# One attention block unrolled: masks added by matmuls, maxima taken over pairs of banks, all first-layer maps in row half 0

## The chip, the cores and the metric

One core of a Trainium2 chip runs the whole program in one launch. The metric is the time on the device in microseconds. Before the change it is 2570.03 us, the median of three runs (2569.72 to 2571.52).

## The reference, cut to what matters

Two causal attentions over 2 sequences of 1024 tokens are computed from the same normalised input, then a gated feed-forward layer. The first attention is differential: 32 heads of dimension 16, two score maps for each head, and 4 heads share one pair of keys.

```python
B, S, H = hidden_states.shape                     # 2, 1024, 512
s1 = jnp.einsum('bhqd,bhkd->bhqk', q1, k1) * scale + causal
s2 = jnp.einsum('bhqd,bhkd->bhqk', q2, k2) * scale + causal
a1 = jax.nn.softmax(s1.astype(jnp.float32), axis=-1).astype(q1.dtype)
a2 = jax.nn.softmax(s2.astype(jnp.float32), axis=-1).astype(q1.dtype)
aw = a1 - lam_full * a2
attn = jnp.einsum('bhqk,bhkd->bhqd', aw, v) * (1.0 - LAMBDA_INIT)
...
# second attention: 16 heads of dimension 32
scores = jnp.einsum('bhqd,bhkd->bhqk', q, k) / np.sqrt(HD).astype(np.float32)
scores = jnp.where(causal, scores, jnp.finfo(scores.dtype).min)
probs = jax.nn.softmax(scores, axis=-1)
out = jnp.einsum('bhqk,bkhd->bqhd', probs, v).reshape(b, s, d)
```

## The kernel before

The attention block goes through 40 groups of four maps: 32 groups for the first layer, 8 for the second. The high and low parts of each q and k are stacked along the rows of the array, so that one matmul sums the products of the parts. For each group the scores are computed twice: once by rows of queries, in 12 pieces for each map, of which VectorE takes the row maxima (adding a mask tile in the same instruction), and once transposed, with the negated maxima as two more rows of the stack, for ScalarE's exponentials. In the transposed scores the diagonal blocks get their mask by a bf16 matmul of an identity with a tile of -1e30. The products with the values follow three steps behind, in four column strips of the array. TensorE mixes the transposed scores of the running group with the pieces of the next one. Seven rounds of four groups run in a hardware loop, the last three are written out.

Of the kernel before, what the change touches and what calls it, by code (L numbers as in the profile page):

```python
# [24 lines left out]
F32 = mybir.dt.float32  # L25
# [5 lines left out]
P = 128  # L31
# [139 lines left out]
def project_block(nc, ins, scr, w0, w1, wp, v0, v1, ident, xin, x_loaded):  # L171

    with ExitStack() as ctx:
# [468 lines left out]
        def _(pool):  # L642
# [30 lines left out]
            with pool.Fori(0, NCH - 1) as ch:  # L673
# [12 lines left out]
NP = len(PIECES)  # L686

# [5 lines left out]
TURNS = 3  # L693
PROBS = 3
EARLY = 28
LAG = 3
SECOND_MAX_ROW = len(PASSES) * D1
BANKS = 3


APART = 2000
FP32R_LEAST = 256

PARTS = MAPS + 1
# [8 lines left out]
def piece_stream():  # L713

    work = [0]
    for k in range(NS):
        s, old = (k + LAG) % NS, (k + 1) % NS
        diagonal = P if s in DIAGONAL else 0
        work += [work[-1] + (m + 1) * (max(columns(s), FP32R_LEAST) + diagonal) for m in range(MAPS)]
        work[-1] += 2 * columns(old)  # L720
        work.append(work[-1] + 2 * columns(old))
    order = [(EARLY + n) % (MAPS * NP) for n in range(MAPS * NP)]
    maxima = [0]
    for n in order:
        maxima.append(maxima[-1] + 64 + PIECES[n % NP][2])
    return [sum(m * work[-1] < w * maxima[-1] for m in maxima[:-1]) if w else 0 for w in work]


STREAM = piece_stream()

COMPLETE = next(p for p in range(NS * PARTS) if STREAM[p + 1] >= MAPS * NP - EARLY)
ROWS_AT, ROWS_READ_AT = COMPLETE + 8, COMPLETE + 9
OUT0_AT, OUT1_AT = 4 * PARTS, NS * PARTS - 2


class Layer:


    def __init__(self, first_round, groups, d, combos, own_keys, scale, differential, q_scr, k_scr, v, out):
        self.first_round = first_round  # L740
        self.rounds = groups // RING
        self.d = d
        self.combos = combos
        self.kmaps = MAPS if own_keys else 1
        self.scale = scale
        self.differential = differential
        self.max_row = len(combos) * d
        self.loads = 2 * len(combos) + 1
        self.q_scr, self.k_scr, self.v, self.out = q_scr, k_scr, v, out


def attention_block(nc, layers, zero_rows, neg_lambda, ident):

    LAST = layers[1].first_round + layers[1].rounds - 1
    groups = (LAST + 1) * RING

    def layer_at(rnd):

        return layers[1] if isinstance(rnd, int) and rnd >= layers[1].first_round else layers[0]

    def loads_through(rnd):  # L770

        before = 16 * layers[0].loads * layers[1].first_round if layer_at(rnd) is layers[1] else 0
        return (rnd - layer_at(rnd).first_round) * (16 * layer_at(rnd).loads) + 16 * layer_at(rnd).loads + before

    def result_of(i, u):

        if layer_at(i) is layers[0]:
            return i * (RING // 2) + u // 2
        return layers[1].first_round * (RING // 2) + (i - layers[1].first_round) * RING + u

    with ExitStack() as ctx:
# [11 lines left out]
        mask = sb("mask", [P, HALF + P])  # L793
        ident_b = sb("ident_b", [P, P], BF16)
        future = sb("future", [P, P], BF16)
        vst = sb("v_stack", [P, 2, MAPS, QB, 32])
        tops = sb("tops", [P, 2, MAPS, QB])
        pair = sb("pair", [P, 2, MAPS, QB // 2, 2])
        ntop = sb("neg_top", [P, 2, MAPS, QB])
        ntop_r = sb("neg_top_hi", [P, MAPS, QB], F32R)  # L800
# [7 lines left out]
        ps_s = psum("scores", [P, BANKS, HALF])  # L808
        ps_t = psum("scores_t", [P, BANKS, HALF])
        ps_o = psum("out", [P, HALF])  # L810
        ps_x = psum("turn", [P, HALF])

        loaded = [sem(f"loaded{u}") for u in range(RING)]
        q_pad = sem("q_pad")
        k_pad = sem("k_pad")
        k_ones = sem("k_ones")
        maps_pad = sem("maps_pad")
        mask_zero = sem("mask_zero")
        mask_ready = sem("mask_ready")
        v_zeroed = sem("v_zeroed")  # L820
        v_ready = sem("v_ready")
        scored = sem("scored")
        topped = sem("topped")
        top_step = sem("top_step")
        tops_split = sem("tops_split")
        turned = sem("turned")
        turn_read = sem("turn_read")
# [4 lines left out]
        future_ready = sem("future_ready")  # L832
# [3 lines left out]
        prod_done = sem("prod_done")  # L836
        stored = [sem(f"stored{c}") for c in range(2)]
        divided = sem("divided")
# [3 lines left out]
        PIECES_G = MAPS * NP  # L842

        def iterate(eng, body):
# [4 lines left out]
            for i in range(layers[0].rounds - 1, LAST):  # L849
                for u in range(RING):  # L850
                    body(i, u, RING)
            for u in range(RING):
                body(LAST, u, RING - 1 - u)

        def after(i, u, n):

            return i * RING + (u + n), (u + n) % RING, i + (u + n) // RING

        def scored_step(i, u, k, ahead):

            if k + LAG < NS:
                return i, u, k + LAG
            return (*after(i, u, 1)[:0:-1], k + LAG - NS) if ahead else None

        def summed_step(i, u, k, ahead):

            if k + 1 < NS:
                return i, u, k + 1
            return (*after(i, u, 1)[:0:-1], 0) if ahead else None

        def pieces_of(p, ahead):

            first, last = EARLY + STREAM[p], EARLY + STREAM[p + 1]
            return (range(first, min(last, PIECES_G)) if ahead else (),
                    range(max(first - PIECES_G, 0), max(last - PIECES_G, 0)) if ahead > 1 else ())

        def prologue_pieces(n):

            bounds = [0] + [EARLY - (LAG * MAPS - k) * 14 // (LAG * MAPS) for k in range(LAG * MAPS + 1)]
            return range(bounds[n], bounds[n + 1])  # L880

        @block.sync
        def _(sp):
            def load(rnd, u, first_load=False):
                lay = layer_at(rnd)
                rows = MAPS * lay.d
                g = (rnd - lay.first_round) * RING + u
                pairs = rnd * (RING // 2) + u // 2
                for n, (a, c) in enumerate(lay.combos):
                    at = slice(n * lay.d, (n + 1) * lay.d)  # L890
                    if lay.differential:
                        q_src = lay.q_scr[bass.ds(pairs * rows, rows), u % 2, a, :]
                        k_src = lay.k_scr[bass.ds(pairs * lay.d, lay.d), u % 2, c, :]
                    else:
                        q_src = lay.q_scr[bass.ds(g * rows, rows), a, :]
                        k_src = lay.k_scr[bass.ds(g * rows, rows), c, :]
                    sp.dma_start(f32(qst[at, u]), q_src.rearrange("(m d) n -> d m n", m=MAPS)).then_inc(loaded[u], 16)
                    sp.dma_start(f32(kst[at, u, 0:lay.kmaps]), k_src.rearrange("(m d) n -> d m n", m=lay.kmaps)).then_inc(loaded[u], 16)
                if first_load:

                    sp.wait_ge(q_pad, u + 1)
                sp.dma_start(f32(qst[lay.max_row:lay.max_row + 2, u]), zero_rows).then_inc(loaded[u], 16)

            def set_rows(g, slot, lay):

                sp.wait_ge(rows_read, g + 1)
                sp.nop(nofuse=True)
                for a in range(2):
                    row = f32(qst[lay.max_row + a:lay.max_row + a + 1, slot])
                    sp.dma_start(row.rearrange("o m (i n) -> o (m i) n", n=P),  # L910
                                 mrow[a * 32:a * 32 + 32]).then_inc(rows_set, 16)

            def store(i, u, c):

                n, lay = result_of(i, u), layer_at(i)
                sp.wait_ge(divided, 2 * n + c + 1)
                sp.nop(nofuse=True)
                if lay.differential:

                    b = i // (NKV // (RING // 2))  # L920
                    dst = lay.out.rearrange("p t k e -> p (t k) e")[:, bass.ds(b * (QB * NKV - NKV) + n + c * (QB // 2 * NKV),
                                                                         QB // 2, NKV), :]
                else:
                    g = (i - lay.first_round) * RING + u
                    dst = lay.out[:, bass.ds(g * QB + c * (QB // 2), QB // 2), :]
                sp.dma_start(dst, result[:, c]).then_inc(stored[c], 16)

            def body(i, u, ahead):
                stores = u % 2 or not layer_at(i).differential
                if stores:  # L930
                    store(i, u, 0)
# [8 lines left out]
                if stores:  # L940
                    store(i, u, 1)
# [964 lines left out]
```

## Time and profile before

| what | before |
|---|---|
| time, median of three | 2570.03 us |
| span of the profiled execution | 2569.6 us |
| PE busy | 2373.1 us (92%), 13448 matmuls |
| DVE busy | 1732.6 us (67%), 5053 instructions |
| ACT busy | 1108.4 us (43%), 2380 instructions |
| maxima (L1117) | 1920 x 573 ns, and 1280 accumulator reads of 141 ns |
| score pieces (L968) | 1920 matmuls, 740.9 us busy |
| transposed scores (L1003) | 1920 matmuls, 672.1 us busy |
| their masks (L1009) | 1280 matmuls of 128 columns, 296.9 us busy |
| products with the values (L1027) | 3840 matmuls, 410.5 us busy |
| feed-forward matmul of 512 columns (L1614) | 1536 matmuls, 365.4 us busy |

The products with the values run from 458.6 to 1918 us of the span. PE is TensorE, DVE VectorE, ACT ScalarE; PEld is TensorE's loading of weights, which overlaps its matmuls. Matmuls are pipelined, so a PE that shows busy is not one at its peak. PEclk is the granted share of the full clock, 2.4 GHz.

### The profile page before, as it was taken

Reading aid. Unit: us, or ns where it says so; the run is one execution under the profiler, and the core shown is the slowest. Engines: PE = TensorE matmul, PEld = TensorE weight load, DVE = VectorE, ACT = ScalarE, POOL = GpSimd, SP = SyncE. Lnnn points to the kernel's source line nnn. Section 1 sums busy time; section 2 is a strip of 40 time slices with the busy share of each in tenths; the row PEclk is TensorE's granted clock in tenths of the full one; section 3 lists DMA queues with packets and bytes.
Section 4 is the critical chain, followed back from the end, with each engine's and each line's share of the span. In section 5 each row is a group of like instructions: output and inputs, shape, how many; then the busy total and the mean of one; then the engine's idle time right before and its main releaser. Section 6 shows DMA issues by size and latency. Waiting matters only on the chain. (4 is left out here: it accounts for less than half of the span.)

```text
span 2569.6 us, 55416 instructions
## 1 busy us (share of the span) xinstructions
PE 2373.1 (92%) x13448; PEld 1546.4 (60%) x13448; DVE 1732.6 (67%) x5053; ACT 1108.4 (43%) x2380; POOL 298.6 (12%) x240
## 2 busy tenths in 40 slices
PE   3779786999999999999999999999988799999999
PEld 3667663554555555454555555555547588888887
DVE  4877776887878878787887888888823544444443
ACT  3334320665656656565665666666661210111110
POOL 1543347000000000000000000000000111111111
PEclk9899895999999999999999999999998899999999
DMA  4344447133233233233323334455007200000001
GB/s 161 148 172 154 165 156 110 25 47 40 37 50 47 37 38 49 36 42 50 44 35 42 49 54 86 101 108 110 9 26 299 58 25 25 24 24 24 24 1 66
DMA packets 93819, 179.73 MB, mean 70 GB/s; under 512 B 27698, under 2 KB 40498, under 8 KB 92466
## 3 DMA queue, kind: packets, MB, share of 16 engines
q1 hardware_dynamic: 93524, 176.20, 30.3%
q8 instruction: 135, 2.21, 0.4%
q14 instruction: 160, 1.31, 0.2%
HBM read 113.48 MB, written 60.85 MB: 68 GB/s over the span
## 5 line engine op out<-in xcount | busy, mean ns | idle before, releaser
L1117 DVE CUSTOM_DVE_ANT_0 att_scores<-att_scores,att_mask 128x512 f32<-128x512 f32 (+3 forms) x1920 | 1055.0, 573 | 291.2 <-PE att_scores L968 261.3
L1074 ACT ACTIVATE att_probs<-att_scores_t 128x512 f32<-128x512 f32 (+3 forms) x1920 | 844.9, 491 | 528.5 <-PE att_scores_t L1009 365.5
L968 PE MATMUL att_scores<-att_k_stack,att_q_stack 128*128 128x512 f32 (+2 forms) x1920 | 740.9, 412 | 20.2 <-DMA att_q_stack<-zero_rows_scratch 15.8
L1003 PE MATMUL att_scores_t<-att_q_stack,att_k_stack 128*128 128x512 f32 (+2 forms) x1920 | 672.1, 390 | 35.8 <-issue 30.6
L968 PEld LDWEIGHTS att_scores<-att_k_stack,att_q_stack 128*128 128x128 f32 x1920 | 364.0, 198 | 303.2 <-issue 292.4
L1003 PEld LDWEIGHTS att_scores_t<-att_q_stack,att_k_stack 128*128 128x128 f32 x1920 | 368.8, 194 | 150.1 <-issue 130.0
L1027 PE MATMUL att_out<-att_probs,att_v_stack 128*32 128x512 f32 (+3 forms) x3840 | 410.5, 500 | 0.0
L1614 PE MATMUL ps_gate_up<-ht_all,win 128*128 128x512 f32 x1536 | 365.4, 390 | 15.9 <-DVE win L1690 15.9
L1614 PEld LDWEIGHTS ps_gate_up<-ht_all,win 128*128 128x128 f32 x1536 | 289.5, 189 | 76.4 <-issue 16.2
L1009 PE MATMUL att_scores_t<-att_future,att_ident_b 128*128 128x128 bf16 x1280 | 296.9, 232 | 0.0
L1668 ACT ACTIVATE gate_tanh<-ps_gate_up 128x512 f32<-128x512 f32 x64 | 38.3, 598 | 471.5 <-PE ps_gate_up L1614 471.5
L1699 DVE SCALAR_TENSOR_TENSOR gate<-gate_tanh,ps_gate_up 128x512 f32<-128x512 f32 x64 | 44.0, 687 | 274.2 <-ACT gate_tanh L1668 274.2
L1009 PEld LDWEIGHTS att_scores_t<-att_future,att_ident_b 128*128 128x128 bf16 x1280 | 124.0, 97 | 157.5 <-issue 107.8
L1117 DVE DVE_READ_ACCUMULATOR2_ANT att_pair<- 128x1 f32 x1280 | 180.2, 141 | 0.0
L1632 PE MATMUL ps_down<-wdown,gate_up_parts 128*128 128x512 f32 x768 | 179.1, 389 | 0.0
L1248 POOL COPY att_v_stack<-v 128x136 f32 (+2 forms) x40 | 15.1, 378 | 1404.2 <-PE att_out L1027 1403.6
L1632 PEld LDWEIGHTS ps_down<-wdown,gate_up_parts 128*128 128x128 f32 x768 | 144.1, 188 | 29.9
L1741 POOL TENSOR_TENSOR gate_up_parts<-gate_up,gate_up_parts 128x512 fp32r<-128x512 f32 x64 | 82.9, 1295 | 480.3 <-DVE gate_up_parts L1707 480.3
L1027 PEld LDWEIGHTS att_out<-att_probs,att_v_stack 128*32 128x32 f32 x3840 | 76.2, 108 | 103.1 <-issue 87.8
L340 PE MATMUL pj<-x1t,w 128*128 128x512 f32 x384 | 101.9, 428 | 34.3 <-DVE ht L552 29.4
L340 PE MATMUL pj<-xnt,w 128*128 128x512 f32 x480 | 116.1, 400 | 10.5 <-ACT q_raw L433 6.2
L340 PEld LDWEIGHTS pj<-x1t,w 128*128 128x128 f32 x384 | 78.6, 207 | 55.7 <-issue 36.7
(136 smaller groups left out, 1700.1 us busy)
## 6 DMA issues: line engine op xcount, KB each, us to landing
att_q_stack<-q_parts SPq DMA_DIRECT2D x128, 256.0 KB
q_parts<-q_parts SPq DMA_DIRECT2D x48, 512.0 KB, 2.7
k_parts<-q_parts SPq DMA_DIRECT2D x24, 512.0 KB, 3.0
att_q_stack<-q_parts SPq DMA_DIRECT2D x24, 512.0 KB
att_k_stack<-k_parts SPq DMA_DIRECT2D x24, 512.0 KB
h_parts<-ht SPq DMA_DIRECT2D x16, 512.0 KB, 3.3
att_k_stack<-k_parts SPq DMA_DIRECT2D x128, 64.0 KB
ht_all<-h_parts SPq DMA_DIRECT2D x2, 4096.0 KB, 22.8
```

The lines of the kernel that those rows point to most:

```text
L340: mm = nc.tensor.matmul(pj[:, u % 2, :], w[:, a, k, col:col + P], xt[:, c, k, :], start=(k == 0 and n == 0), stop=(k == KT - 1 and n == 2))
L968: nc.tensor.matmul(ps_s[:, n % BANKS, 0:width], qst[:, slot, m, r * P:(r + 1) * P], kst[:, slot, m % lay.kmaps, k0:k0 + width], start=True ...
L1003: mm = nc.tensor.matmul(ps_t[:, n % BANKS, start:HALF], kst[:, u, m % lay.kmaps, j * P:(j + 1) * P], qst[:, u, m, c * HALF + start:(c + 1) ...
L1009: mm = nc.tensor.matmul(ps_t[:, n % BANKS, lo:lo + P], ident_b[:], future[:], start=False, stop=True)
L1027: mm = nc.tensor.matmul(ps_o[32 * m:32 * m + 32, lo:HALF], vst[:, u % 2, m % lay.kmaps, j, :], probs[:, s % PROBS, m, lo:HALF], start=(j = ...
L1074: nc.scalar.activation(probs[:, s % PROBS, m, lo:HALF], ps_t[:, n % BANKS, lo:HALF], ACT.Exp, scale=layer_at(i).scale).then_inc(exped, 1)
L1117: nc.vector.tensor_tensor_reduce(out=ps_s[:, n % BANKS, 0:keys], in0=ps_s[:, n % BANKS, 0:keys], in1=zeros, scale=1.0, scalar=-3e38, op0=A ...
L1614: mm = nc.tensor.matmul(ps_g[:, f, w], win[:, slot, a, w, k, at], ht[:, x, k, cols], start=(k == 0 and n == 0), stop=last and w == 1)
L1632: mm = nc.tensor.matmul(ps_y[:, t], gp[:, c % 2, a, f, t * P:(t + 1) * P], wdown[:, slot, x, f, :], start=(f == 0 and n == 0), stop=(f == ...
L1668: nc.scalar.activation(th[:, f], ps_g[:, f, 0], ACT.Tanh, scale=0.5).then_inc(gate_tanh, 1)
L1699: nc.vector.scalar_tensor_tensor(gate[:, f], th[:, f], 1.0, ps_g[:, f, 0], ALU.add, ALU.mult).then_inc(gate_step, 1)
L1741: nc.gpsimd.tensor_tensor(gp[:, c % 2, LO, f], gu[:, f], f32(gp[:, c % 2, HI, f]), ALU.subtract).then_inc(gp_ready, 1)
```

## The change

The hardware loop is gone and all 40 groups are written out, with constant semaphore values and without the nops behind the waits. The maxima are taken by one reduction over two banks, the pieces of two maps, without a mask tile; TensorE adds the mask into the diagonal pieces by bf16 matmuls. In the first layer an identity and a mask cut into two halves of 64 rows are used, so that each mask, also that of the transposed scores, takes two matmuls, all in rows 0 to 63. The first layer's stack has three products of 16 rows and two rows of maxima (50 rows) in place of four and two (66). The pieces are in another order, four banks in two slots hold them and the transposed outputs, and the padding of the stacks is gone. `tiles` is 1 in both layers.

```diff
-PIECES = tuple(piece for i, keys in enumerate(range(P, S + P, P)) for piece in
-               ([(i, 0, keys)] if keys <= HALF else
-                [(i, 0, min(HALF, keys - 2 * P)), (i, min(HALF, keys - 2 * P), max(keys - HALF, 2 * P))]))
+PIECES = ((3, 0, 512), (1, 0, 256), (5, 0, 512), (4, 384, 256), (6, 0, 512), (5, 512, 256),
+          (7, 0, 512), (2, 0, 384), (7, 512, 512), (4, 0, 384), (6, 512, 384), (0, 0, 128))
...
+SLOTS = 2
 BANKS = 3
...
-            with eng.Fori(0, layers[0].rounds - 1) as i:
-                for u in range(RING):
-                    body(i, u, RING)
...
-                    pe.wait_ge(topped, g * PIECES_G + n + 1)
-                    pe.nop(nofuse=True)
-                    width = max(keys, FP32R_LEAST)
-                    nc.tensor.matmul(ps_s[:, n % BANKS, 0:width], qst[:, slot, m, r * P:(r + 1) * P],
-                                     kst[:, slot, m % lay.kmaps, k0:k0 + width],
-                                     start=True, stop=True).then_inc(scored, 1)
...
+            def scores(g, n):
...
+                bank = free_slot()
+                width = max(keys, FP32R_LEAST)
+                lo = keys - P
+                for h in range(2):
...
+                        m = 2 * h + j
+                        q = qst[0:lay.top_row, u, m, r * P:(r + 1) * P]
+                        k = kst[0:lay.top_row, u, m % lay.kmaps, k0:k0 + width]
+                    mm = nc.tensor.matmul(ps_s[:, bank + h, 0:width], q, k, start=True, stop=not diagonal)
+                if diagonal and lay.differential:
+                    for h in range(2):
+                        for a in range(2):
+                            mm = nc.tensor.matmul(ps_s[:, bank + h, lo:keys], ident_h[:, a], mask_h[:, a],
+                                                  start=False, stop=a == 1)
+                elif diagonal:
+                    for h in range(2):
+                        mm = nc.tensor.matmul(ps_s[:, bank + h, lo:keys], ident_b[:], mask_b[:], start=False, stop=True)
+                mm.then_inc(filled, 1)
...
+            def scores_t(g, s, j):
...
+                for h in range(2):
+                    n = UNITS_T * g + MAPS * s + 2 * j + h
...
+                    if n >= BANKS:
+                        pe.wait_ge(exped, n - BANKS + 1)
+                    mm = nc.tensor.matmul(ps_t[:, n % BANKS, start:HALF], k, q, start=True, stop=s not in DIAGONAL)
...
+                for h in range(2):
+                    n = UNITS_T * g + MAPS * s + 2 * j + h
+                    if lay.differential:
+                        nc.tensor.matmul(ps_t[:, n % BANKS, lo:lo + P], ident_h[:, 0], future_h[:, 0], start=False, stop=False)
+                        nc.tensor.matmul(ps_t[:, n % BANKS, lo:lo + P], ident_h[:, 1], future_h[:, 1],
+                                         start=False, stop=True).then_inc(scored_t, 1)
...
-                    nc.vector.tensor_tensor_reduce(out=ps_s[:, n % BANKS, 0:keys], in0=ps_s[:, n % BANKS, 0:keys], in1=zeros,
-                                                   scale=1.0, scalar=-3e38, op0=ALU.add, op1=ALU.max,
-                                                   accum_out=top).then_inc(topped, 1)
...
+            def maxima(g, n):
+                (j, piece), par = unit_of(n), g % 2
+                r, k0, keys = PIECES[piece]
+                at = r if k0 == 0 else QB + r - QB // 2
+                bank = next_bank()
+                nc.vector.tensor_reduce(tops[:, par, j::PAIRS, at], ps_s[:, bank:bank + 2, 0:keys], AX.X, ALU.max,
+                                        negate=True).then_inc(freed, 1)
...
-                Layer(0, 2 * B * NKV, D0, ((HI, HI), (HI, LO), (LO, HI), (LO, LO)), False, 1.0 / math.sqrt(D0), True,
-                      scr["q0"], scr["k0"], v0, attn_dram),
...
+                Layer(0, 2 * B * NKV, D0, 1, 1, 1.0 / math.sqrt(D0), True, scr["q0"], scr["k0"], v0, attn_dram),
```

## Rows read from the trace of the kernel before

**Rows 1.** Busy time by stretch: PE, PEld, DVE, ACT, POOL (instructions), PEclk, DMA share, GB/s.
```profile
1200.00:1400.00 200.00, 188.97 (x1210) 102.62 (x1202) 152.96 (x549) 114.63 (x259) 1.83 (x6) 0.97 0.34 44
...
1700.00:1800.00 100.00, 99.53 (x658) 53.40 (x656) 81.61 (x296) 61.46 (x140) 2.01 (x3) 1.00 0.51 105
```

**Rows 2.** Waits from 1000 to 1400 us: total us, times, longest us.
```profile
ACT att_probs L1074 <- PE att_scores_t L1009: 108.1, 101, 7.8
DVE att_scores L1117 <- PE att_scores L968: 76.5, 137, 5.9
...
PE att_scores_t L1003 <- issue: 15.6, 3, 5.3
...
PE att_scores_t L1003 <- ACT att_probs L1074: 0.5, 3, 0.2
```

**Rows 3.** Timeline around 1204 us: start us, length us, engine, line, operation.
```profile
1204.04 0.23 PE L1009 MATMUL att_scores_t<-att_future,att_ident_b 128*128 128x128 bf16 x1
...
1204.34 0.23 PE L1009 MATMUL att_scores_t<-att_future,att_ident_b 128*128 128x128 bf16 x1
```

More of the change, by code:

```diff
@@ L710, in columns @@
     return HALF - max(0, P * j - HALF * c)
[L713 to L726, printed above, removed]
@@ L729, with diagonal_piece, __init__ @@
[L729 to L733, printed above, removed]
+def diagonal_piece(n):
+    r, k0, keys = PIECES[n]
+    return k0 + keys == P * (r + 1)
 class Layer:
-    def __init__(self, first_round, groups, d, combos, own_keys, scale, differential, q_scr, k_scr, v, out):
-        self.first_round = first_round
-        self.rounds = groups // RING
+    def __init__(self, first, groups, d, tiles, kmaps, scale, differential, q_scr, k_scr, v, out):
+        self.first = first
+        self.groups = groups
@@ L742, in __init__, with attention_block, layer_of, constant_rows @@
         self.d = d
-        self.combos = combos
-        self.kmaps = MAPS if own_keys else 1
+        self.tiles = tiles
+        self.kmaps = kmaps
         self.scale = scale
         self.differential = differential
-        self.max_row = len(combos) * d
-        self.loads = 2 * len(combos) + 1
+        self.top_row = len(PASSES) * d
         self.q_scr, self.k_scr, self.v, self.out = q_scr, k_scr, v, out
[L752 to L779, printed above, removed]
+def attention_block(nc, layers, ones_rows, neg_lambda, ident):
+    GROUPS = layers[1].first + layers[1].groups
+    def layer_of(g):
+        return layers[1] if g >= layers[1].first else layers[0]
+    def constant_rows(g):
+        lay = layer_of(g)
+        return 1 if g - lay.first < RING else 0
+    def loads_of(g):
+        return 2 * len(PASSES) * layer_of(g).tiles + constant_rows(g)
+    def loads_through(g):
+        return 16 * sum(loads_of(n) for n in range(g % RING, g + 1, RING))
+    def rows_through(g):
+        return 16 * sum(2 * layer_of(n).tiles for n in range(g + 1))
+    def result_of(g):
+        return g // 2 if layer_of(g) is layers[0] else layers[1].first // 2 + g - layers[1].first
@@ L855, in after @@
[L855 to L875, printed above, removed]
@@ L877, in prologue_pieces, with unit_of, scored_step, summed_step @@
-        def prologue_pieces(n):
-            bounds = [0] + [EARLY - (LAG * MAPS - k) * 14 // (LAG * MAPS) for k in range(LAG * MAPS + 1)]
-            return range(bounds[n], bounds[n + 1])
+        def unit_of(n):
+            return n // NP, n % NP
+        def scored_step(g, k):
+            g1, s = (g, k + LAG) if k + LAG < NS else (g + 1, k + LAG - NS)
+            return (g1, s) if g1 < GROUPS else None
+        def summed_step(g, k):
+            g1, s = (g, k + 1) if k + 1 < NS else (g + 1, 0)
+            return (g1, s) if g1 < GROUPS else None
@@ L882, in _, with unit_at @@
+        def unit_at(g, q):
+            g1, n = (g + 1, EARLY + q) if EARLY + q < UNITS_G else (g + 2, EARLY + q - UNITS_G)
+            return (g1, n) if g1 < GROUPS else None
         @block.sync
         def _(sp):
[L884 to L902, printed above, removed]
@@ L904, in set_rows, with load @@
-            def set_rows(g, slot, lay):
-                sp.wait_ge(rows_read, g + 1)
[L907 to L915, printed above, removed]
+            def load(g):
+                lay, u = layer_of(g), g % RING
+                for h in range(lay.tiles):
+                    base = P // 2 * h
+                    for n, (a, c) in enumerate(PASSES):
+                        at = slice(base + n * lay.d, base + (n + 1) * lay.d)
+                        if lay.differential:
+                            pair, s = g // 2, g % 2
+                            maps = MAPS // lay.tiles
+                            q0 = (pair * MAPS + h * maps) * lay.d
+                            q_src = lay.q_scr[q0:q0 + maps * lay.d, s, a, :]
+                            k_src = lay.k_scr[pair * lay.d:(pair + 1) * lay.d, s, c, :]
+                        else:
+                            maps = MAPS
+                            q0 = (g - lay.first) * MAPS * lay.d
+                            q_src = lay.q_scr[q0:q0 + maps * lay.d, a, :]
+                            k_src = lay.k_scr[q0:q0 + maps * lay.d, c, :]
+                        sp.dma_start(f32(qst[at, u, 0:maps]),
+                                     q_src.rearrange("(m d) n -> d m n", m=maps)).then_inc(loaded[u], 16)
+                        sp.dma_start(f32(kst[at, u, 0:lay.kmaps]),
+                                     k_src.rearrange("(m d) n -> d m n", m=lay.kmaps)).then_inc(loaded[u], 16)
+                    if constant_rows(g):
+                        top = base + lay.top_row
+                        sp.dma_start(f32(kst[top:top + 2, u, 0:lay.kmaps]),
+                                     ones_rows[:, 0:lay.kmaps]).then_inc(loaded[u], 16)
@@ new lines, in set_rows @@
+            def set_rows(g):
+                lay, u = layer_of(g), g % RING
+                maps = MAPS // lay.tiles
+                sp.wait_ge(rows_read, g + 1)
+                for h in range(lay.tiles):
+                    for a in range(2):
+                        top = P // 2 * h + lay.top_row + a
+                        row = f32(qst[top:top + 1, u, 0:maps])
+                        src = a * MAPS * QB + h * maps * QB
+                        sp.dma_start(row.rearrange("o m (i n) -> o (m i) n", n=P),
+                                     mrow[src:src + maps * QB]).then_inc(rows_set, 16)
@@ L947, in _ @@
+            load(2)
+            load(3)
+            set_rows(0)
+            for g in range(GROUPS):
+                store(g, 0)
+                if g + 1 < GROUPS:
+                    set_rows(g + 1)
+                if g + RING < GROUPS:
+                    sp.wait_ge(scored_t, UNITS_T * (g + 1))
+                    load(g + RING)
+                store(g, 1)
             for c in range(2):
-                sp.wait_ge(stored[c], 16 * result_of(LAST, RING - 1) + 32)
+                sp.wait_ge(stored[c], 16 * (result_of(GROUPS - 1) + 1))
@@ L1012, in pv @@
[L1012 to L1015 removed]
+                    mm = nc.tensor.transpose(ps_s[:, bank, q * P:(q + 1) * P], osb[:, c, q * P:(q + 1) * P], ident[:])
+                mm.then_inc(filled, 1)
+            def scores_t(g, s, j):
+                lay, u = layer_of(g), g % RING
+                c, jk = STEPS[s]
+                start = HALF - max(columns(s), FP32R_LEAST)
+                keys, cols = slice(jk * P, (jk + 1) * P), slice(c * HALF + start, (c + 1) * HALF)
+                if s == 0 and j == 0:
+                    pe.wait_ge(rows_set, rows_through(g))
+                for h in range(2):
+                    n = UNITS_T * g + MAPS * s + 2 * j + h
+                    if lay.tiles == 2:
+                        at = slice(P // 2 * h, P // 2 * h + lay.top_row + 2)
+                        k, q = kst[at, u, 0, keys], qst[at, u, j, cols]
+                    else:
+                        m = 2 * h + j
+                        k, q = kst[0:lay.top_row + 2, u, m % lay.kmaps, keys], qst[0:lay.top_row + 2, u, m, cols]
+                    if n >= BANKS:
+                        pe.wait_ge(exped, n - BANKS + 1)
+                    mm = nc.tensor.matmul(ps_t[:, n % BANKS, start:HALF], k, q, start=True, stop=s not in DIAGONAL)
+                    if s not in DIAGONAL:
+                        mm.then_inc(scored_t, 1)
+                if s not in DIAGONAL:
+                    return
+                lo = HALF - columns(s)
+                for h in range(2):
+                    n = UNITS_T * g + MAPS * s + 2 * j + h
+                    if lay.differential:
+                        nc.tensor.matmul(ps_t[:, n % BANKS, lo:lo + P], ident_h[:, 0], future_h[:, 0], start=False, stop=False)
+                        nc.tensor.matmul(ps_t[:, n % BANKS, lo:lo + P], ident_h[:, 1], future_h[:, 1],
+                                         start=False, stop=True).then_inc(scored_t, 1)
+                    else:
+                        nc.tensor.matmul(ps_t[:, n % BANKS, lo:lo + P], ident_b[:], future_b[:],
+                                         start=False, stop=True).then_inc(scored_t, 1)
@@ L1016, in pv @@
+            def pv(g, s):
+                lay = layer_of(g)
                 c, j = STEPS[s]
                 lo = HALF - columns(s)
-                pe.wait_ge(exped, UNITS_T * g + MAPS * (s + 1) + BANKS + APART)
-                pe.nop(nofuse=True)
+                pe.wait_ge(exped, UNITS_T * g + MAPS * (s + 1))
                 if s == 0:
                     pe.wait_ge(v_ready, g + 1)
-                    pe.nop(nofuse=True)
-                if j == ORDER[c][0] and not first:
+                if j == ORDER[c][0] and 2 * g + c > 0:
@@ L1051, in _ @@
-            pe.wait_ge(future_ready, 2)
-            pieces(0, 0, 0, range(PIECES_G), ones=1)
-            turn_rows(0, None)
-            pieces(0, 0, 1, prologue_pieces(0), ones=RING)
-            for n in range(LAG * MAPS):
-                scores_t(0, 0, n // MAPS, n % MAPS)
-                pieces(0, 0, 1, prologue_pieces(n + 1))
-            pv(0, 0, 0, first=True)
-            iterate(pe, body)
+                    step, old = scored_step(g, k), summed_step(g, k)
+                    for n in range(PER_STEP):
+                        if step:
+                            scores_t(*step, n)
+                        if k == NS - 1 and n == PER_STEP - 1:
+                            turn_out(g, 1)
+                        unit = unit_at(g, PER_STEP * k + n)
+                        if unit:
+                            scores(*unit)
@@ new lines, in body @@
+                    if k == ROWS_STEP and g + 1 < GROUPS:
+                        turn_rows(g + 1)
+                    if old:
+                        pv(*old)
+                    if k == OUT0_STEP:
+                        turn_out(g, 0)
+            pe.wait_ge(halves_ready, 96)
+            for n in range(UNITS_G):
+                scores(0, n)
+            turn_rows(0)
+            for n in range(EARLY - PAIRS * LAG):
+                scores(1, n)
+            for n in range(PAIRS * LAG):
+                scores_t(0, n // PAIRS, n % PAIRS)
+                scores(1, EARLY - PAIRS * LAG + n)
@@ new lines, in _, with next_bank @@
+            entry = 0
+            def next_bank():
+                nonlocal entry
+                dve.wait_ge(filled, entry + 1)
+                bank = 2 * (entry % SLOTS)
+                entry += 1
+                return bank
+            def maxima(g, n):
[5 more added lines that the diff above has]
+                                        negate=True).then_inc(freed, 1)
@@ new lines, in read_rows, with turned, cols @@
+            def read_rows(g):
+                bank = next_bank()
+                if g:
+                    dve.wait_ge(rows_set, rows_through(g - 1))
+                nc.vector.tensor_copy(mrow[0:2 * MAPS * QB], ps_s[0:2 * MAPS * QB, bank, 0:P]).then_inc(rows_read, 1)
+                dve.wait_ge(rows_read, g + 1)
+                dve.sem_inc(freed, 1)
+            def turned(bank):
+                return ps_s[:, bank].rearrange("p (q e) -> p q e", e=32)
+            def cols(t):
+                return t.rearrange("p b (m d) -> p (b m) d", d=D0)
@@ new lines, in reciprocals, with divide @@
+            def reciprocals(g, c):
+                bank = next_bank()
+                nc.vector.reciprocal(rec[:, c], turned(bank)[:, :, D0]).then_inc(rec_done, 1)
+                return bank
+            def divide(g, c, bank):
+                differential = layer_of(g).differential
+                over = rec[:, c].rearrange("p (q o) -> p q o", o=1).broadcast_to([P, HALF // 32, D0])
+                dve.wait_ge(rec_done, 2 * g + c + 1)
+                if not differential and result_of(g):
+                    dve.wait_ge(stored[c], 16 * result_of(g))
+                part = result[:, c] if not differential else prod[:] if g % 2 else kept[:, c]
+                nc.vector.tensor_tensor(cols(part), turned(bank)[:, :, 0:D0], over, ALU.mult).then_inc(scaled, 1)
+                dve.wait_ge(scaled, 2 * g + c + 1)
+                dve.sem_inc(freed, 1)
+                if not differential:
@@ L1198, in _, with body @@
-            maxima(0, 0, 0, range(PIECES_G))
-            for stage in range(4):
-                split_tops(0, 0, stage)
-            read_rows(0, 0, first=True)
-            maxima(0, 0, 1, range(EARLY))
-            iterate(dve, body)
-            dve.wait_ge(turn_read, TURNS * groups)
+            def body(g):
+                for k in range(NS):
+                    for n in range(PER_STEP):
+                        if k == NS - 1 and n == PER_STEP - 1:
+                            divide(g, 1, reciprocals(g, 1))
+                            difference(g, 1)
+                        unit = unit_at(g, PER_STEP * k + n)
+                        if unit:
+                            maxima(*unit)
+                    if k == ROWS_STEP and g + 1 < GROUPS:
+                        read_rows(g + 1)
+                    if k == OUT0_STEP:
+                        count = entry
+                        bank = reciprocals(g, 0)
+                        if g + 1 < GROUPS:
+                            least_of_pieces(g + 1, count)
+                        divide(g, 0, bank)
+                        if g + 1 < GROUPS:
+                            high_tops(g + 1)
+                        difference(g, 0)
+                        if g + 1 < GROUPS:
+                            low_tops(g + 1)
@@ L1272 @@
+            copy_values(0)
+            for g in range(1, GROUPS):
+                copy_values(g)
 FG = 256
```

408 lines of the change are left out of this document (133 added, 275 removed).

## The prediction

> In the attention stage the kernel is bound by TensorE. It shows PE busy for 99.53 of 100 us in the part without a hardware loop [rows 1], VectorE and ScalarE wait for its scores, and it hardly waits for them [rows 2]. VectorE, busy 0.82 of the time, is second. So the halving of the maxima's instructions, from 48 reductions with a mask tile and their accumulator reads to 24 plain reductions a group, frees an engine that is already waiting.
>
> The masks move onto TensorE. In each of the 32 first-layer groups the 8 diagonal pieces of each of 4 maps get two 128-column bf16 matmuls (64), and the 32 masks of the transposed scores become 64: 96 more. The second layer's 8 groups get 32 more each. A pair of 384 and 128 columns repeats every 0.30 us [rows 3]: 512 columns take 0.213 us at 2.4 GHz, so 0.085 us is overhead of the two. One mask more costs 0.053 us for its columns and, I estimate, some 0.015 us more. That is 96 x 0.068 = 6.5 us a group, 209 us in the first layer, and 17 us in the second. Using one row half does not shorten a matmul, whose time goes by columns.
>
> The loop goes away. Its return shows as three stalls of TensorE, 15.6 us in 400 us [rows 2], and the clock dips with it, 0.97 against 1.00 [rows 1]: by instruction counts (1210 in 200 us against 658 in 100) the looped groups run some 6% longer, about 2 us in each of 28 groups, 60 us back. I take another 10 us for the nops and for VectorE's rare hold on the banks. Sum: 2570 + 209 + 17 - 60 - 10 = 2726 us.
>
> The strongest way to the other side is that the overheads are those of waits and nops, not of the array, and that masks in one row half run nearly hidden: then the loop's 60 us and 2 us a group remain as gains, and the time is about 2480 us.
>
> I predict 2725 us, between 2630 and 2800; faster 0.10, within 0.2% 0.02, slower 0.88.

## The result, and the profile after

The changed kernel takes 3700.16 us (median of 4 runs, 3691.35 to 3714.48) against 2569.88 us before: 1.4394 times as long, 95% interval 1.4375 to 1.4412. The prediction was 2725 us, slower but at most 2800 us.

The page of the kernel after: the busy line of each engine, then from the 40 slices PE, VectorE and the granted clock, then the groups that answer to those of before.

```profile
span 3689.5 us, 43273 instructions
...
PE 3510.7 (95%) x16776; PEld 2276.4 (62%) x16776; DVE 1553.4 (42%) x2132; ACT 1101.8 (30%) x2380; POOL 255.0 (7%) x217
...
PE   5878699999999999999999999999999987999999
...
DVE  5787433333333333333333333333356634434343
...
PEclk9988655555555555555555555555589998999999
...
L1105 DVE TENSOR_REDUCE att_neg_tops<-att_scores 128x2 f32<-128x1024 f32 x960 | 913.8, 959 | 1508.1 <-PE att_scores L955 812.4
...
L995 PE MATMUL att_scores_t<-att_q_stack,att_k_stack 50*128 50x512 f32 (+5 forms) x1920 | 880.6, 552 | 4.7 <-ACT att_probs L1068 4.7
L951 PE MATMUL att_scores<-att_k_stack,att_q_stack 48*128 48x512 f32 (+5 forms) x1920 | 848.1, 538 | 32.5 <-DMA att_future_halves<-att_future_b 24.8
...
L1022 PE MATMUL att_out<-att_probs,att_v_stack 128*32 128x512 f32 (+3 forms) x3840 | 651.0, 767 | 0.0
...
L955 PE MATMUL att_scores<-att_mask_halves,att_ident_halves 64*128 64x128 bf16 x2048 | 331.2, 315 | 0.0
```

The line to read first is PEclk. From the sixth slice to the twenty-ninth it stands at 5, half of full speed, while PE is busy in every one of these slices. VectorE did what it was meant to: 960 reductions, 913.8 us, in place of 1920 and their accumulator reads. But it sits idle for 1508.1 us before them, mostly waiting for TensorE. The products with the values (L1022), which the change did not touch, grew from 500 to 767 ns each. An instruction that the change left alone and that still gets slower points at the clock, not at the work.

Busy time by stretch of the same kernel, columns as in the rows of before; the first-layer part, the turn between the layers, the second layer.

```profile
1600.00:1800.00 200.00, 200.00 (x916) 117.17 (x909) 69.54 (x87) 61.28 (x138) 0.91 (x3) 0.50 0.13 18
...
2690.00:2700.00 10.00, 10.00 (x49) 4.92 (x48) 2.99 (x4) 2.98 (x7) 0.00 (x0) 0.56 0.31 75
2700.00:2710.00 10.00, 10.00 (x76) 5.55 (x79) 5.30 (x7) 5.24 (x13) 0.67 (x1) 1.00 1.05 205
...
2900.00:3000.00 100.00, 96.60 (x699) 55.03 (x699) 61.33 (x86) 57.69 (x134) 2.00 (x3) 1.00 0.13 29
```

PEclk is 0.50 (1.2 GHz) through the first layer and 1.00 (2.4 GHz) from 2700 us, with no idle time in between. The second layer's score pieces, over 96 rows, run from about 2687 us; the transposed scores are still the first layer's then (50 rows, until about 2742 us). GpSimd copies the values once for each group, so its copies mark the groups.

The timeline of GpSimd after: two first-layer groups, two second-layer groups.

```profile
1625.99 0.30 POOL L1219 COPY att_v_stack<-v 128x136 f32<-128x136 f32 x1 [71.98 <-PE att_out L1022]
1698.28 0.30 POOL L1219 COPY att_v_stack<-v 128x136 f32<-128x136 f32 x1 [71.98 <-PE att_out L1022]
...
2863.00 0.67 POOL L1219 COPY att_v_stack<-v 128x544 f32<-128x544 f32 x1 [37.18 <-PE att_out L1022]
2900.85 0.67 POOL L1219 COPY att_v_stack<-v 128x544 f32<-128x544 f32 x1 [37.18 <-PE att_out L1022]
```

The same view before the change: the return of the loop, an ordinary group, and two written-out groups of the second layer.

```profile
1052.90 0.30 POOL L1248 COPY att_v_stack<-v 128x136 f32 x1 [35.38 <-PE att_out L1027]
1096.19 0.31 POOL L1248 COPY att_v_stack<-v 128x136 f32 x1 [42.99 <-PE att_out L1027]
1131.70 0.31 POOL L1248 COPY att_v_stack<-v 128x136 f32 x1 [35.21 <-PE att_out L1027]
...
1753.22 0.67 POOL L1248 COPY att_v_stack<-v 128x544 f32<-128x544 f32 x1 [34.79 <-PE att_out L1027]
1789.18 0.67 POOL L1248 COPY att_v_stack<-v 128x544 f32<-128x544 f32 x1 [35.29 <-PE att_out L1027]
```

A first-layer group takes 72.3 us after (1698.28 - 1625.99). Before, it took 37.7 us on average in the loop (the same point of the round comes again after 150.66 us, four groups) and about 35.5 us written out. A second-layer group takes 37.85 us, against about 35.5 before. From the copy for group 2 to the copy for group 32 there lie 2164.9 us after and 1119.1 us before: 1046 of the 1120 us between the two profiled spans arise there.

The timeline of TensorE and of its weight loads after, one unit of transposed scores with its masks.

```profile
1606.49 1.01 PE L995 MATMUL att_scores_t<-att_q_stack,att_k_stack 50*128 50x384 f32 x2
...
1607.30 0.33 PE L1004 MATMUL att_scores_t<-att_future_halves,att_ident_halves 64*128 64x128 bf16 x1
...
1607.43 0.31 PE L1005 MATMUL att_scores_t<-att_future_halves,att_ident_halves 64*128 64x128 bf16 x1
...
1607.53 0.31 PE L1004 MATMUL att_scores_t<-att_future_halves,att_ident_halves 64*128 64x128 bf16 x1
...
1607.64 0.31 PE L1005 MATMUL att_scores_t<-att_future_halves,att_ident_halves 64*128 64x128 bf16 x1
```

The masks begin 0.10 to 0.13 us apart, which is 128 columns at 1.2 GHz (0.107 us). TensorE isn't waiting between them; it is running at half speed.

### The profile page after: what moved, and what is told of

Read it like the earlier page. It is cut to its first block and busy times, and to the rows that moved or that the text cites. A ratio compares the mean times of both kernels' runs of the same rounds, so it can differ in the third digit from the quotient of the medians.

```text
span 3689.5 us, 43273 instructions
## 1 busy us (share of the span) xinstructions
PE 3510.7 (95%) x16776; PEld 2276.4 (62%) x16776; DVE 1553.4 (42%) x2132; ACT 1101.8 (30%) x2380; POOL 255.0 (7%) x217
## 5 line engine op out<-in xcount | busy, mean ns | idle before, releaser
L1105 DVE TENSOR_REDUCE att_neg_tops<-att_scores 128x2 f32<-128x1024 f32 x960 | 913.8, 959 | 1508.1 <-PE att_scores L955 812.4
L995 PE MATMUL att_scores_t<-att_q_stack,att_k_stack 50*128 50x512 f32 (+5 forms) x1920 | 880.6, 552 | 4.7 <-ACT att_probs L1068 4.7
L951 PE MATMUL att_scores<-att_k_stack,att_q_stack 48*128 48x512 f32 (+5 forms) x1920 | 848.1, 538 | 32.5 <-DMA att_future_halves<-att_future_b 24.8
L995 PEld LDWEIGHTS att_scores_t<-att_q_stack,att_k_stack 50*128 50x128 f32 (+1 forms) x1920 | 479.9, 290 | 569.2 <-issue 469.1
L1022 PE MATMUL att_out<-att_probs,att_v_stack 128*32 128x512 f32 (+3 forms) x3840 | 651.0, 767 | 0.0
L951 PEld LDWEIGHTS att_scores<-att_k_stack,att_q_stack 48*128 48x128 f32 (+1 forms) x1920 | 509.7, 303 | 109.7 <-DMA att_future_halves<-att_future_b 25.0
L955 PE MATMUL att_scores<-att_mask_halves,att_ident_halves 64*128 64x128 bf16 x2048 | 331.2, 315 | 0.0
L955 PEld LDWEIGHTS att_scores<-att_mask_halves,att_ident_halves 64*128 64x128 bf16 x2048 | 196.1, 146 | 131.7 <-issue 106.8
L1004 PE MATMUL att_scores_t<-att_future_halves,att_ident_halves 64*128 64x128 bf16 x1024 | 273.4, 316 | 0.0
L1005 PE MATMUL att_scores_t<-att_future_halves,att_ident_halves 64*128 64x128 bf16 x1024 | 265.3, 308 | 0.0
L1004 PEld LDWEIGHTS att_scores_t<-att_future_halves,att_ident_halves 64*128 64x128 bf16 x1024 | 139.7, 144 | 129.7 <-issue 105.1
L1624 ACT ACTIVATE gate_tanh<-ps_gate_up 128x512 f32<-128x512 f32 x64 | 38.3, 598 | 471.9 <-PE ps_gate_up L1570 471.9
L1022 PEld LDWEIGHTS att_out<-att_probs,att_v_stack 128*32 128x32 f32 x3840 | 91.8, 132 | 103.8 <-ACT att_probs L1068 52.4
L1005 PEld LDWEIGHTS att_scores_t<-att_future_halves,att_ident_halves 64*128 64x128 bf16 x1024 | 147.6, 144 | 0.0
```

What stands on the lines that cost most here:

```text
L951: mm = nc.tensor.matmul(ps_s[:, bank + h, 0:width], q, k, start=True, stop=not diagonal)
L955: mm = nc.tensor.matmul(ps_s[:, bank + h, lo:keys], ident_h[:, a], mask_h[:, a], start=False, stop=a == 1)
L995: mm = nc.tensor.matmul(ps_t[:, n % BANKS, start:HALF], k, q, start=True, stop=s not in DIAGONAL)
L1004: nc.tensor.matmul(ps_t[:, n % BANKS, lo:lo + P], ident_h[:, 0], future_h[:, 0], start=False, stop=False)
L1005: nc.tensor.matmul(ps_t[:, n % BANKS, lo:lo + P], ident_h[:, 1], future_h[:, 1], start=False, stop=True).then_inc(scored_t, 1)
L1022: mm = nc.tensor.matmul(ps_o[32 * m:32 * m + 32, lo:HALF], vst[:, g % 2, m % lay.kmaps, j, :], probs[:, s % PROBS, m, lo:HALF], start=(j = ...
```

## The experiments

The theory: the half clock is due to the first layer's matmuls lying in one half of the array's rows. The rivals: the many short mask matmuls, or the writing out and pairing of the work.

### All rows for the scores, masks still cut

The first-layer score matmuls span 128 rows, zeros above the stack, as before the change. The cut masks stay.

```diff
+        self.score_rows, self.t_rows = (128, 128) if differential else (self.top_row, self.top_row + 2)
...
-                        q = qst[0:lay.top_row, u, m, r * P:(r + 1) * P]
-                        k = kst[0:lay.top_row, u, m % lay.kmaps, k0:k0 + width]
+                        q = qst[0:lay.score_rows, u, m, r * P:(r + 1) * P]
+                        k = kst[0:lay.score_rows, u, m % lay.kmaps, k0:k0 + width]
...
-                        k, q = kst[0:lay.top_row + 2, u, m % lay.kmaps, keys], qst[0:lay.top_row + 2, u, m, cols]
+                        k, q = kst[0:lay.t_rows, u, m % lay.kmaps, keys], qst[0:lay.t_rows, u, m, cols]
```

It also zeroes the stacks once, and the two rows of maxima in q before each reuse.

> The changed kernel, with one thing undone: the first layer's score matmuls and transposed score matmuls span all 128 rows again, the rows above the stack filled with zeros; the masks stay cut into halves of 64 rows. Theory (the clock of TensorE fell because the first layer's matmuls lie in one row half): the granted clock in the first layer returns from 0.50 to about 1.0, a group takes about 38 to 42 us in place of 72.3, and the kernel about 2650 to 2750 us. First rival (the many short mask matmuls hold the clock down): it stays at 0.50 and the time at 3700 us. Second rival (writing the loop out, or the order of the work in pairs, did it): likewise 3700 us.

Measured: 2867.05 us, 1.1147 times the kernel before (1.1123 to 1.1171). Busy time by stretch:

```profile
1000.00:1200.00 200.00, 200.00 (x1454) 110.74 (x1452) 110.94 (x149) 96.28 (x220) 1.22 (x4) 1.00 0.18 26
```

The clock is 1.00 and the masks are the same in number and form, so they were not what held it down, nor was the unrolling or the pairing. A group takes 45.3 us, 3 us more than expected, and the kernel 117 us more than the range given; the kernel with whole masks, two sections below, shows where the 3 us of a group go.

### Whole masks, scores still in the half

```diff
-                if diagonal and lay.differential:
+                if diagonal and lay.differential and False:
...
-                    if lay.differential:
+                    if lay.differential and False:
                         nc.tensor.matmul(ps_t[:, n % BANKS, lo:lo + P], ident_h[:, 0], future_h[:, 0], start=False, stop=False)
```

The first-layer masks take the branch of the second layer: one 128-row matmul each.

> The changed kernel, with the first layer's masks as one 128-row matmul each, as in the second layer, and the stacks still in 48 and 50 rows. Theory (row half): the long matmuls still lie in one half, the clock stays at 0.50; 64 fewer mask matmuls a group at 0.10 to 0.11 us each, as the half clock shows them, save 6.8 us in each of 32 groups, so about 3480 us. Rival (the half-row masks hold the clock down): the clock goes to 1.0 and the time under 2700 us.

Measured: 3673.39 us, one run. Busy time by stretch:

```profile
1000.00:1200.00 200.00, 200.00 (x741) 95.59 (x739) 70.67 (x95) 60.95 (x139) 0.92 (x3) 0.50 0.13 18
```

The clock stays at 0.50, although the 64 mask matmuls of each group (and the products with the values, as in every kernel) span all rows. The 6.8 us a group that I expected for 64 fewer matmuls came out as 0.4 us (71.9 against 72.3). The expectation left out what it costs to change between matmuls in the half and matmuls over all rows. With whole masks each group makes 32 such changes there and back; at the 0.2 us that the next section reads for one, they would take back 6.4 us. That is an estimate, and no run separates it. The time lies 193 us above the expected 3480 us.

### All rows and whole masks

Both edits together.

> Both at once: the first layer's scores over all 128 rows with zeros above the stack, and its masks as one 128-row matmul each. Theory (row half): nothing is left in the half, the clock is 1.0 and the group costs about what the second layer's costs, 37.9 us, so about 2580 to 2610 us; the difference to the run with cut masks is the price of the 64 added masks at full clock, 3.4 to 4.5 us a group, 110 to 145 us. Rival (unrolling or pairing did it): the clock stays at 0.50, over 3400 us.

Measured: 2622.49 us, 1.0198 times the kernel before (1.0181 to 1.0215), clock 1.00, and 12 us above the range given. That is 245 us less than with cut masks, 7.4 us a first-layer group (37.9 against 45.3) and not 3.4 to 4.5. Busy time by stretch:

```profile
1000.00:1200.00 200.00, 193.60 (x1406) 111.26 (x1405) 129.14 (x175) 114.16 (x265) 1.53 (x5) 1.00 0.21 31
```

The timelines show one unit of transposed scores, 384 columns for each of two maps, with its masks, up to the next score matmul. With cut masks and all rows:

```profile
1604.05 0.62 PE L1005 MATMUL att_scores_t<-att_q_stack,att_k_stack 128*128 128x384 f32 x2
...
1604.60 0.23 PE L1014 MATMUL att_scores_t<-att_future_halves,att_ident_halves 64*128 64x128 bf16 x1
...
1604.78 0.22 PE L1015 MATMUL att_scores_t<-att_future_halves,att_ident_halves 64*128 64x128 bf16 x1
...
1604.93 0.73 PE L961 MATMUL att_scores<-att_k_stack,att_q_stack 128*128 128x512 f32 x2
```

With whole masks and all rows:

```profile
1604.39 0.62 PE L1005 MATMUL att_scores_t<-att_q_stack,att_k_stack 128*128 128x384 f32 x2
...
1604.85 0.29 PE L1018 MATMUL att_scores_t<-att_future_b,att_ident_b 128*128 128x128 bf16 x2
...
1604.95 0.71 PE L961 MATMUL att_scores<-att_k_stack,att_q_stack 128*128 128x512 f32 x2
```

The unit takes 0.88 us with cut masks and 0.56 us with whole ones. Two more matmuls of 128 columns are 0.11 us of the 0.32 us; the rest lies at the two borders: 0.55 against 0.46 us from the scores to the first mask, 0.15 us from the last cut mask to the next scores. This fits what the Trainium skill says in TensorEngine Tiling (Array Packing), section Key Properties, that changing the tiling mode drains the engine. The page gives no time; here going there and back costs some 0.2 us in this unit. Over a whole group it comes out lower: of the 7.4 us, 3.4 us are the columns of 64 masks at 2.4 GHz, and the other 4.0 us over 32 changes there and back are 0.12 us each.

### The kernel before, with its stack in one row half

The kernel before the change, loop, maxima and masks untouched. Its first-layer stack has three products and two rows of maxima in rows 0 to 49, and its score matmuls span these rows.

```diff
-        self.max_row = len(combos) * d
+        self.max_row = 32 if differential else len(combos) * d
+        self.rows = 50 if differential else P
...
-                    nc.tensor.matmul(ps_s[:, n % BANKS, 0:width], qst[:, slot, m, r * P:(r + 1) * P],
-                                     kst[:, slot, m % lay.kmaps, k0:k0 + width],
+                    nc.tensor.matmul(ps_s[:, n % BANKS, 0:width], qst[0:lay.rows, slot, m, r * P:(r + 1) * P],
+                                     kst[0:lay.rows, slot, m % lay.kmaps, k0:k0 + width],
...
-                Layer(0, 2 * B * NKV, D0, ((HI, HI), (HI, LO), (LO, HI), (LO, LO)), False, 1.0 / math.sqrt(D0), True,
+                Layer(0, 2 * B * NKV, D0, PASSES, False, 1.0 / math.sqrt(D0), True,
```

The transposed scores are cut in the same way.

> The kernel before the change, with its loop, its maxima and its masks as they were, and only the first layer's stack moved into rows 0 to 49 (three products in place of four), its score matmuls spanning these 50 rows. Theory (row half): this alone takes the clock of the first layer from 0.97 towards 0.50 and its groups from 37.7 to some 65 to 70 us, so about 3450 to 3600 us. Its masks span 128 rows, so a clock that falls only in part would show that the share of the array's rows in use counts. Rivals (masks, pairing, unrolling): about 2570 us, the clock as before.

Measured: 3657.65 us, one run. Busy time by stretch:

```profile
1000.00:1200.00 200.00, 198.99 (x654) 90.55 (x657) 88.31 (x300) 69.57 (x142) 0.91 (x3) 0.52 0.13 19
```

The stack in one row half, with nothing else of the change, brings 1088 us. That it sums three products in place of four is not the reason: the two kernels above that sum three over all rows ran at 1.00. The 0.52 is not a steady level. Here, with the masks over 128 rows, the clock rose now and then for a few us and fell back to 0.50 (from 1100 to 1120 us its mean was 0.59). The time lies 58 us above the range given: a group took 71.7 us on average, not 65 to 70.

### 66 rows in place of 128

From the kernel with all rows and whole masks, with one number changed.

```diff
-        self.score_rows, self.t_rows = (128, 128) if differential else (self.top_row, self.top_row + 2)
+        self.score_rows, self.t_rows = (66, 66) if differential else (self.top_row, self.top_row + 2)
```

> The kernel with full-row scores and whole masks (2622.49 us, clock 1.00 in the first layer) with one number changed: the first layer's score matmuls span 66 rows in place of 128, the stack's 50 and 16 of zeros, just over the half. Theory A (what matters is whether a matmul is confined to one half of the rows): the clock stays at 1.0 and the time at about 2620 us. Theory B (what matters is how many rows a matmul spans, zeros or not): 66 is near the 50 that ran at 0.50 and far from the 98 that ran at 1.00 in the second layer, so the clock falls to 0.50 in the first layer and the time goes to about 3600 to 3680 us.

Measured: 2647.14 us, one run. Busy time by stretch, early and in the middle of the first layer:

```profile
480.00:520.00 40.00, 40.00 (x202) 22.84 (x205) 19.60 (x26) 17.57 (x39) 0.00 (x0) 0.65 0.07 12
520.00:540.00 20.00, 19.66 (x147) 11.47 (x140) 12.59 (x17) 11.75 (x30) 0.30 (x1) 1.00 0.27 32
540.00:560.00 20.00, 19.00 (x115) 10.26 (x114) 10.68 (x18) 9.11 (x21) 0.00 (x0) 0.83 0.13 24
...
1000.00:1200.00 200.00, 192.95 (x1395) 110.65 (x1394) 128.54 (x178) 113.24 (x262) 1.52 (x5) 1.00 0.22 31
```

Theory A holds in the main: 66 rows, just over the half and 16 of them zeros, keep the full clock in most of the stage. But they are not as good as 128. Of the 25 us to the 128-row kernel 18 lie at the start, where the clock rises later (the copy for group 2 comes at 523.68 against 505.62 us). The other 7 us come from two stretches in which the clock fell to 0.50 for a few us and rose again: the first is the 0.83 between 540 and 560 us, the second lies between 1300 and 1320 us (0.82 and 0.83 in its two halves). The group around each took 41.1 us in place of about 38. The kernel with 128 rows shows no such fall in its first layer once the clock has risen. So, as far as one run tells, the number of rows spanned still counts a little above 64.

### Eight groups with all rows, then the half

The first run's kernel, with all rows only for groups 0 to 7.

```diff
-                        q = qst[0:lay.score_rows, u, m, r * P:(r + 1) * P]
-                        k = kst[0:lay.score_rows, u, m % lay.kmaps, k0:k0 + width]
+                        q = qst[0:lay.score_rows if g < 8 else lay.top_row, u, m, r * P:(r + 1) * P]
+                        k = kst[0:lay.score_rows if g < 8 else lay.top_row, u, m % lay.kmaps, k0:k0 + width]
```

The transposed scores are cut in the same way.

> The kernel with full-row scores and cut masks (2867.05 us, first-layer groups of 45.3 us at clock 1.00), in which only the first 8 of the 32 first-layer groups span 128 rows and the other 24 go back to 48 and 50 rows, as in the change. It asks whether work in one row half lets the full clock fall, or only never lifts it after the idle start of the stage. Theory A (it can't hold the clock): the clock is 1.0 in the first groups and falls back to 0.50 when the half-row groups begin; 24 groups at 72.3 us and 8 at about 45: about 3480 us. Theory B (it only fails to lift it): the clock stays at 1.0 to the end of the stage, the half-row groups take 40 to 43 us, and the kernel some 2750 to 2820 us.

Measured: 3454.32 us, one run. Busy time by stretch:

```profile
800.00:810.00 10.00, 10.00 (x79) 5.40 (x77) 6.43 (x8) 4.99 (x12) 0.00 (x0) 1.00 0.00 1
...
830.00:840.00 10.00, 10.00 (x79) 5.30 (x78) 6.22 (x6) 5.82 (x12) 0.00 (x0) 1.00 0.41 57
...
850.00:860.00 10.00, 10.00 (x79) 6.05 (x72) 6.71 (x8) 6.18 (x14) 0.00 (x0) 1.00 0.00 0
860.00:870.00 10.00, 9.66 (x80) 5.73 (x79) 6.30 (x12) 4.96 (x12) 0.00 (x0) 1.00 0.02 5
870.00:880.00 10.00, 10.00 (x62) 5.54 (x63) 4.11 (x4) 3.91 (x8) 0.00 (x0) 0.72 0.24 42
880.00:900.00 20.00, 20.00 (x95) 11.18 (x92) 6.18 (x8) 5.43 (x13) 0.30 (x1) 0.50 0.23 31
```

Theory A holds. From 776 us the pieces lie in the half, while the transposed scores still span all rows: the clock stays at 1.00, and a group takes about 44 us. From 836 us the transposed scores lie in the half too, and between 870 and 880 us the clock falls to 0.50. TensorE was busy in all of these 10 us. Its one pause in the 10 us before was 0.34 us, at 865 us; between 820 and 830 us it had stood idle for 0.25 us and the clock had stayed. So half-row work both fails to lift the clock after an idle start and fails to hold it; that the short pause played a part was not excluded. The kernel takes 26 us less than the 3480 expected, as the ninth group still ran almost wholly at 1.00.

## Why the prediction was wrong

**The main cause.** In the first layer the change puts every score matmul into rows 0 to 63 of the array, and TensorE's granted clock stays at 0.50 (1.2 GHz) there. A group of four maps takes 72.3 us in place of 37.7, which is 1107 us in 32 groups, of the 1130 us that the kernel lost. Undoing the row half alone (all 128 rows, filled with zeros, with the cut masks kept) brought the clock back to 1.00 and the time from 3700 to 2867 us. Moving the stack into the half alone, in the kernel before the change, took it from 2570 to 3658 us.

**The step that failed** said that using one row half does not shorten a matmul, whose time goes by columns. The columns part was right: at half clock the masks start 0.10 to 0.13 us apart, 128 columns at 1.2 GHz. But the sum took as given that 512 columns last 0.213 us, that is, the 2.4 GHz of the rows before, and those rows came from matmuls over 128 rows. It did not ask whether the clock would stay. The Trainium skill, TensorE: Matmul & The Clock Gate, section What's actually happening, says that the clock is set by how busy TensorE has been, with idle stretches sending it back to the lower level. By that rule the change, which leaves PE busy for 200.00 of 200 us, would have kept 2.4 GHz. The runs disagree. The changed kernel ran at 0.50 with no pause for over 2200 us. And in a kernel whose first eight groups span all rows and the later ones the half, the clock fell from 1.00 to 0.50 within 39 us of the last score matmul's move into the half, in which TensorE was idle for 0.4 us in all.

**Which other reasons were excluded.** The short mask matmuls did not hold the clock down: with them unchanged and the scores over all rows it was 1.00; with whole masks and the scores in the half it was 0.50 (3673 us). The unrolling, the pairs and the plain reductions did not either: the looped kernel with its old maxima had 0.52 once its stack lay in the half. The idle start of the stage was not needed for it: after eight groups over all rows at 1.00, the clock fell once the half-row groups ran, and the kernel took 3454 us. Not tried was whether work in rows 64 to 127 alone would do the same. With the scores over 66 rows (16 of them zeros) and whole masks the clock was 1.00 in most of the first layer and the kernel took 2647 us, 25 us more than with 128 rows; so crossing row 64 is most of it, but, by that one run, not all.

**What bounds the stage** was named rightly: TensorE. VectorE's reductions went from 1920 with accumulator reads to 960, and its busy time in the kernel from 1732.6 to 1553.4 us, and nothing came of it. It waited for TensorE before and waits longer now. The sum also counted 10 us back for nops and for VectorE's hold on the banks. No run separates the nops, but the hold grew where the clock is full: in the second layer TensorE waited 1.2 us a group for the maxima (4.8 us from 2830 to 2980 us), against nothing before (from 1620 to 1790 us).

**The loop's return** was sized about rightly, though not by the counts that were named. The forecast read from 1210 matmuls in 200 us against 658 in 100 that looped groups run 6% longer; these two counts give 8.8%. The 6% is right all the same: four looped groups took 150.7 us, four written-out ones 4 x 35.5, which is 2.2 us a group. From group 2 to group 32 the kernel before took 1119 us, and 30 groups of 35.5 us would take 1065: 54 us for the loop, against 60 predicted. No run took the loop away alone.

**The masks at full clock.** The prediction put 0.068 us on each added mask. Where whole masks were added, in the second layer, a group grew from about 35.5 to 37.85 us: 2.4 us for 32, or 0.075 us each. That it is so close is partly luck, as half of the 2.4 us is TensorE's wait for the maxima. Cut masks among 128-row scores cost far more than their columns: 7.4 us for 64 more matmuls in each first-layer group, of which 3.4 us are columns. The rest fits the changes between 64-row and 128-row matmuls, 0.06 to 0.1 us for each. That price is not in the changed kernel between scores and masks, where both lie in the half.

**What the sum would have been worth.** In the kernel whose rows changed after eight groups, the ninth group ran in the half and still at 1.00 for nearly its whole length. From the first to the forty-seventh of its 48 transposed score matmuls it took 38.3 us (835.97 to 874.29 us). The same stretch of the same group took 68.0 us in the changed kernel, where a group takes 72.3 us. By that ratio a group at full clock would take about 40.7 us. This is an estimate from one group. It gives 3700 - 32 x (72.3 - 40.7) = about 2690 us, inside the range and near the 2725 forecast. Against a written-out group of 35.5 us it leaves 5.2 us for the 96 added masks, 0.054 us each in place of 0.068 (with whatever else the writing out did to a group). So the items of the sum were about right; the clock, on which all of them stood, was not.

**The other side** of the prediction, masks nearly hidden and 2480 us, isn't borne out. Even with the clock restored and whole masks, the kernel takes 2622 us, 2% more than before. The added masks, with the waits for the maxima that came with the new order, cost more than the loop gives back.

## What to carry to other kernels

Before moving long runs of matmuls into fewer rows of the array, read the granted clock as part of the cost: a matmul's time goes by columns only at a given clock, and durations taken at 1.00 hold only for work of that form. If a stack is short, padding it with zeros over all 128 rows kept the full clock here. With 66 rows the first layer ran at 1.00 too, but the clock rose later and fell twice for a few us, 25 us in all. When an unchanged instruction becomes slower (the products with the values, 500 to 767 ns), look at the clock row before looking for waits.

## What the runs showed of the hardware that was not expected

- TensorE busy for 200.00 of 200 us ran at a granted clock of 0.50 while its score matmuls spanned 48 or 50 rows, and at 1.00 with the same work over 128 rows, the added rows all zeros (3673 against 2622 us, whole masks in both). With 66 rows it ran at 1.00 but for two short falls (2647 us). The products with the values, over 128 rows, were there in all these kernels and did not lift it.
- The clock fell from 1.00 to 0.50 between 870 and 880 us with no idle time in those 10 us (0.34 us in the 10 us before), after the scores moved from 128 to 48 and 50 rows. While only the pieces lay in the half and the transposed scores spanned all rows, it held at 1.00. At the turn of the layers in the changed kernel, with pieces of 96 rows and transposed scores still of 50 rows, it rose from 0.50 to 1.00. So not all of the score work has to leave the half. Which share of the work decides, or whether more than the rows spanned counts, was not measured.
- Changing between 64-row and 128-row matmuls cost about 0.2 us for going and coming back: a unit of two score matmuls and their masks took 0.88 us with four cut masks and 0.56 us with two whole ones, of which the two more matmuls explain 0.11 us. Averaged over a group it was 0.12 us.
- The return of the hardware loop cost 7.7 us each time (a group of 43.3 us in place of about 35.6), from one round of four groups to the next.
